# Four attention projections and an attention loop on one core: who normalises, who copies, who adds, and when the parts are loaded

## The chip, the cores and the metric

The kernel runs on one NeuronCore of a Trainium2 chip. The metric is the device time of one execution in microseconds (us). TensorE (PE) does the matmuls, VectorE (DVE), ScalarE (ACT) and GpSimd (POOL) the element-wise work, and SyncE (SP) issues the transfers of the stages that matter here.

## The reference

A decoder of four layers works on x, 32 sequences of 128 tokens of 128 features (float32). Each layer is

```
x = x + xattn_n(layernorm(x), ctx, ctx)      # 16 heads of 8 features, softmax over 128 keys
x = x + ffn_n(layernorm(x))                  # four different mixtures of experts
```

with one context `ctx` (32 x 128 x 128) for all four. Layer 0's attention is causal, layer 2's takes a mask, layers 1 and 3 have none; layer 3 turns queries and keys by a rotary embedding.

```
q, k, v = layernorm(x) @ Wq + bq, ctx @ Wk + bk, ctx @ Wv + bv
out = softmax(q k^T * scale (+ mask)) v;   x = x + out @ Wo + bo
```

## The kernel before

x stays in SBUF (`x_sb`) as 32 tiles of 128 tokens (NT = 32), in 8 groups of four (NG = 8, GT = 4, GN = 512 columns). The layers follow each other as blocks of code; a block ends when all its engines have ended, SP's queue included, and only then does the next begin. Two blocks of each layer matter here, and one more.

**`project`**. DVE finishes the layernorm's statistics (`ln_vector`, L84 to L94). Then, group by group: normalise four tiles into `xn`, transpose them on PE (L427), copy the bank to `xnT`, multiply by Wq on PE (L434), copy with the bias to `c.qT` (the trace calls it `v_sb`). In layers 0 to 2 DVE normalises (L350) and ACT does both copies (L400, L404). In layer 3 ACT normalises (L392) and copies to `xnT`, and DVE applies the rotation (L218, L220, L363). In layers 0 and 1 two of the eight context groups (`Context`: a matmul for keys, four for values, and ACT's two copies) are also projected here, ahead of the queries; the other six were done in an earlier block.

**Parts ("thirds")**. The scores are bf16 matmuls on three bf16 parts of each float32 query and key. POOL splits a group of 512 columns in a job of four operations (`thirds_first`, `thirds_rest`: L263, L265, L271, L273) into `gates`. SP stores the job to DRAM (L281, 384 KB), waits until it is stored and loads it back in the layout of the matmuls, four transfers of 256 KB (L293), into rings `t_q` and `t_k` of three groups. There are 16 jobs in a layer. Four are made in `project` (keys 0 and 1, queries 0 and 1, in that order), the other twelve in the attention: one before its loop, then half a job in each of the loop's first 22 iterations. In the attention SP stores keys and queries of a group and then issues all eight loads, once the group three before has left the ring (`st_psum`).

**`attend`** is a software pipeline over the 32 tiles. In iteration i PE computes the scores of tile i, and the turned scores of tile i-2; DVE takes the maxima of tile i (L619, four operations), adds the attention's result to x (L631) and takes its statistics (L633) for tile i-6, and divides by the softmax's sum (L642, L646) for tile i-3; ACT takes four exponentials (L661) of tile i-2, copies the weighted values (L673) of tile i-3, and two small tiles (L683, L689); POOL splits the maxima (L706, L708), spreads the values (L719), does its half job of thirds, and once in four iterations adds the output bias to four tiles of x (L732). PE's two last steps of a tile wait for `x_ready`, since `y` and `back` share a bank:

```
                    dve.wait_ge(y_psum, t + 1)
                    dve.wait_ge(bo_added, t // GT + 1)
                    nc.vector.tensor_tensor(c.x[:, t, :], c.x[:, t, :], y, ALU.add).then_inc(x_ready, 1)
```

**`ffn0`'s experts** (242 to 353 us) are a block between layer 0's attention and layer 1's projections, in which POOL has little to do.

Of the kernel before, what the change touches and what calls it, by code (L numbers as in the profile page):

```python
# [13 lines left out]
F32 = mybir.dt.float32  # L14
# [21 lines left out]
EARLY = NG - 2  # L36
SUMS = 4
# [174 lines left out]

def turn(nc, c, n, rot, banks):
# [20 lines left out]

class Thirds:
# [3 lines left out]
    RING, OPS = 3, 4  # L239
    SLOTS = (((0, 0), (0, 1), (1, 2), (1, 2)), ((0, 2), (1, 2), (0, 0), (1, 1)))  # L240
    EARLY = 4

    def __init__(self, nc, c, layer, own):
        self.layer = layer
        self.jobs = [(self.KEY, 0), (self.KEY, 1), (self.QUERY, 0), (self.QUERY, 1)]
        self.jobs += [(side, g) for g in range(2, NG) for side in (self.KEY, self.QUERY)]
# [5 lines left out]
        spare = c.gates.rearrange("p t e -> p (t e)")  # L252
        self.pieces = spare[:, 0:3 * GN].bitcast(BF16).rearrange("p (b s n) -> p b s n", b=2, s=3)
        self.rest = spare[:, 3 * GN:4 * GN]


def thirds_first(nc, c, s, pool, n):

    side, g = s.jobs[n]
    whole = (c.qT, c.keys[s.layer])[side][:, g * GN:(g + 1) * GN]  # L260
    if n >= 2:
        pool.wait_ge(s.stored[n % 2], 16 * (n // 2))
    nc.gpsimd.tensor_copy(s.pieces[:, n % 2, 0, :], whole).then_inc(s.made, 1)  # L263
    pool.wait_ge(s.made, s.OPS * n + 1)
    nc.gpsimd.tensor_tensor(s.rest, whole, s.pieces[:, n % 2, 0, :], ALU.subtract).then_inc(s.made, 1)  # L265


def thirds_rest(nc, c, s, pool, n):

    pool.wait_ge(s.made, s.OPS * n + 2)  # L270
    nc.gpsimd.tensor_copy(s.pieces[:, n % 2, 1, :], s.rest).then_inc(s.made, 1)  # L271
    pool.wait_ge(s.made, s.OPS * n + 3)
    nc.gpsimd.tensor_tensor(s.pieces[:, n % 2, 2, :], s.rest, s.pieces[:, n % 2, 1, :],  # L273
                            ALU.subtract).then_inc(s.made, 1)


def thirds_store(nc, c, s, sp, n):

    side, g = s.jobs[n]
    sp.wait_ge(s.made, s.OPS * (n + 1))  # L280
# [3 lines left out]
def thirds_load(nc, c, s, sp, n, turned_jobs=None):  # L284

    side, g = s.jobs[n]
    sp.wait_ge(s.stored[n % 2], 16 * (n // 2 + 1))
    if g >= s.RING:
        sp.wait_ge(turned_jobs, 4 * GT * (g - s.RING + 1))
    parts = c.thirds[side][g].rearrange("s m j n -> m s (j n)")  # L290
    for k, (a, b) in enumerate(s.SLOTS[side]):
        pair = parts[:, a:b + 1:b - a] if b > a else parts[:, a:a + 1].to_broadcast([32, 2, 4 * GN])
        sp.dma_start(s.rings[side][k::4, g % s.RING].rearrange("p a j n -> p a (j n)"), pair  # L293
                     ).then_inc(s.landed[side][g % s.RING], 16)


def project(nc, c, layer, own):
# [5 lines left out]
    (xn_ready, xt_psum, xt_ready, q_psum, q_ready, turned, shift_ready, bv_wide, bv_psum) = semaphores(  # L303
        nc, c, pre, "xn xtp xt qp q turned shift bvw bvp")
# [6 lines left out]
    with ExitStack() as inner, nc.Block() as block:  # L311
        xn, xnT = scratch(nc, inner, pre, dict(xn=([P, 2, GT, P], F32), xnT=([P, 2, GN], F32)))
        if rope:
            rot, shift = scratch(nc, inner, pre, dict(rot=([P, 2, GN], F32), shift=([P, NT], F32)))
# [7 lines left out]

        @block.sync
        def _(sp):
            thirds_store(nc, c, thirds, sp, 0)
            thirds_store(nc, c, thirds, sp, 1)
            thirds_load(nc, c, thirds, sp, 0)
            thirds_load(nc, c, thirds, sp, 1)
            for n in range(2, thirds.EARLY):
                thirds_store(nc, c, thirds, sp, n)  # L330
                thirds_load(nc, c, thirds, sp, n)

        @block.gpsimd
        def _(pool):
            for n in range(thirds.EARLY):
                if n >= 2:
                    pool.wait_ge(q_ready, n - 1)
                thirds_first(nc, c, thirds, pool, n)
                thirds_rest(nc, c, thirds, pool, n)

        @block.vector
        def _(dve):
            ln_vector(nc, c, dve, ln)

            def normalize(g):
                if g >= 2:
                    dve.wait_ge(xt_psum, g - 1)
                for j in range(GT):
                    t = g * GT + j
                    last = nc.vector.tensor_scalar(xn[:, g % 2, j, :], c.x[:, t, :], c.mv[:, t, 0:1],  # L350
                                                   c.rstd[:, t:t + 1], ALU.subtract, ALU.mult)
                last.then_inc(xn_ready, 1)

            if rope:
                nc.vector.scalar_tensor_tensor(shift[:], c.mv[:, :, 0], -1.0, c.rstd[:], ALU.mult, ALU.mult
                                               ).then_inc(shift_ready, 1)
                for g in range(NG):
                    dve.wait_ge(q_psum, g + 1)
                    if g:
                        dve.wait_ge(q_ready, g)  # L360
                    turn(nc, c, 0, rot, (q_bank[g % 2], other_bank[g % 2])).then_inc(turned, 1)
                    dve.wait_ge(turned, g + 1)
# [1800 lines left out]
```

## Time and profile before

| | us |
|---|---|
| median of 3 runs | 1383.31 (1378.03 to 1389.75) |
| the profiled execution's own time | 1372.67 |
| its span | 1370.9 |
| DVE, ACT, POOL busy | 883.1, 662.9, 545.5 |
| PE busy, mean granted clock | 1057.7, 0.856 |

The profiled execution is 10.6 us faster than the median, and 1.8 us of its time lies outside the span. In the profile a busy PE is not a PE at its peak, because the ends of pipelined matmuls are modelled. The stages begin and end at these times of the span: the projections of layers 0 to 3 take 24.8 to 54.6, 356.1 to 384.6, 711.4 to 741.3 and 960.8 to 991.4; each one's attention follows at once, to 210.6, 515.7, 924 and 1121.5.

### The profile page before, as it was taken

Reading aid. Unit: us, or ns where it says so; the run is one execution under the profiler, and the core shown is the slowest. Engines: PE = TensorE matmul, PEld = TensorE weight load, DVE = VectorE, ACT = ScalarE, POOL = GpSimd, SP = SyncE. Lnnn points to the kernel's source line nnn. Section 1 sums busy time; section 2 is a strip of 40 time slices with the busy share of each in tenths; the row PEclk is TensorE's granted clock in tenths of the full one; section 3 lists DMA queues with packets and bytes.
Section 4 is the critical chain, followed back from the end, with each engine's and each line's share of the span. In section 5 each row is a group of like instructions: output and inputs, shape, how many; then the busy total and the mean of one; then the engine's idle time right before and its main releaser. Section 6 shows DMA issues by size and latency. Waiting matters only on the chain. (4 is left out here: it accounts for less than half of the span.)

```text
span 1370.9 us, 45252 instructions
## 1 busy us (share of the span) xinstructions
PE 1057.7 (77%) x17759; PEld 805.2 (59%) x17759; DVE 883.1 (64%) x2194; ACT 662.9 (48%) x1633; POOL 545.5 (40%) x997
## 2 busy tenths in 40 slices
PE   5698897999769997799807999984689974776640
PEld 4377786566447776489803777763368764444430
DVE  5677776555849886643364566757679857973325
ACT  4366575222448785166602455552558774442210
POOL 2566420100457620442164455210577410367860
PEclk9799999999969998899956899997789985885555
DMA  7654401910346503033215443201556421503338
GB/s 227 191 174 150 151 5 35 311 37 1 108 161 219 196 4 140 27 95 87 73 42 193 147 133 127 77 3 62 170 182 200 134 60 49 215 13 53 51 38 306
DMA packets 116638, 159.28 MB, mean 116 GB/s; under 512 B 15632, under 2 KB 93520, under 8 KB 115664
## 3 DMA queue, kind: packets, MB, share of 16 engines
q1 hardware_dynamic: 108240, 146.97, 32.4%
q0 software_dynamic: 8192, 9.45, 3.5%
q8 instruction: 144, 2.36, 0.7%
q14 instruction: 62, 0.51, 0.1%
HBM read 106.76 MB, written 49.59 MB: 114 GB/s over the span
## 5 line engine op out<-in xcount | busy, mean ns | idle before, releaser
L619 DVE TENSOR_REDUCE a_m<-psum 128x4 f32<-128x512 f32 x512 | 328.7, 683 | 138.2 <-PE psum L517 65.5
L661 ACT ACTIVATE a_pt<-psum 128x512 f32<-128x512 f32 x512 | 294.2, 601 | 164.7 <-PE psum L550 160.9
L509 PE MATMUL psum<-t_q,t_k 32*128 32x128 bf16 x4096 | 173.6, 221 | 6.7 <-ACT a_pt L661 3.4
L509 PEld LDWEIGHTS psum<-t_q,t_k 32*128 32x128 bf16 x4096 | 124.5, 95 | 55.4 <-issue 33.6
L559 PE MATMUL psum<-a_pt,v_x 128*32 128x128 f32 x4096 | 146.5, 282 | 6.3 <-issue 5.3
L502 PE MATMUL psum<-t_k,t_q 32*128 32x128 bf16 x2048 | 117.1, 226 | 34.6 <-PEq L311 20.6
L559 PEld LDWEIGHTS psum<-a_pt,v_x 128*32 128x32 f32 x4096 | 108.5, 112 | 23.1 <-issue 9.6
L706 POOL CAST max_parts<-a_m 128x16 bf16<-128x16 f32 x128 | 25.2, 197 | 233.5 <-DVE a_m L619 233.4
L550 PE MATMUL psum<-a_mt,minus_sb 32*128 32x128 bf16 x2048 | 107.7, 220 | 2.4 <-issue 2.1
L502 PEld LDWEIGHTS psum<-t_k,t_q 32*128 32x128 bf16 x2048 | 75.0, 93 | 38.9 <-issue 25.5
L550 PEld LDWEIGHTS psum<-a_mt,minus_sb 32*128 32x128 bf16 x2048 | 78.8, 96 | 17.1 <-issue 4.3
L517 PE MATMUL psum<-mask_sb,ident_rows 32*128 32x512 bf16 x1024 | 86.0, 394 | 0.0
L273 POOL TENSOR_TENSOR gates<-gates 128x512 bf16<-128x512 f32 x64 | 74.2, 1160 | 5.2
L190 PE MATMUL psum<-ctx_T,w_attn 128*128 128x512 f32 x64 | 44.6, 787 | 34.4 <-PEq L1212 9.2
L427 PE MATMUL psum<-ident_sb,p_xn 128*128 128x128 f32 x128 | 22.8, 308 | 59.5 <-DVE p_xn L350 49.9
L1421 ACT ACTIVATE e_h<-psum,e_w 128x128 f32<-128x128 f32 x192 | 54.8, 369 | 28.4 <-PE psum L1390 28.4
L427 PEld LDWEIGHTS psum<-ident_sb,p_xn 128*128 128x128 f32 x128 | 16.9, 158 | 78.2 <-DVE p_xn L350 61.0
L683 ACT ACTIVATE a_mt<-psum 128x128 bf16<-128x128 bf16 x128 | 34.9, 272 | 56.2 <-PE psum L583 56.0
L1846 DVE TENSOR_SCALAR x_ys<-psum,x_rows 64x128 f32<-64x128 f32 x64 | 22.4, 350 | 56.9 <-DMA sum_rows<-x_ys,w_sumidx 38.9
L1349 POOL DMA_INDIRECT v_sb<-slots_y,w_slot x32 | 30.5, 954 | 69.6 <-DMA slots_y<-e_y 60.5
L263 POOL CAST gates<-k_T 128x512 bf16<-128x512 f32 x24 | 14.6, 610 | 107.9 <-POOLq L64 53.5
L673 ACT ACTIVATE a_pvs<-psum 128x256 f32<-128x256 f32 x128 | 49.0, 383 | 16.8 <-PE psum L559 16.6
(282 smaller groups left out, 2580.4 us busy)
## 6 DMA issues: line engine op xcount, KB each, us to landing
t_k<-thirds SPq DMA_DIRECT2D x128, 256.0 KB, 3.8
t_q<-thirds SPq DMA_DIRECT2D x128, 256.0 KB, 4.1
thirds<-gates SPq DMA_DIRECT2D x64, 384.0 KB, 3.2
sum_rows<-zero_row SPq DMA_DIRECT2D x1, 8448.0 KB, 30.7
end_sums<-sum_rows SPq DMA_DIRECT2D x16, 512.0 KB, 10.4
w_up<-in_f_up SPq DMA_DIRECT2D x1, 4096.0 KB, 16.6
slots_x<-zero_row SPq DMA_DIRECT2D x2, 1536.0 KB, 9.9
e_xb<-slots_x SPq DMA_DIRECT2D x48, 64.0 KB
```

The lines of the kernel that those rows point to most:

```text
L190: last = nc.tensor.matmul(k_bank, s.wk, src, start=True, stop=True)
L273: nc.gpsimd.tensor_tensor(s.pieces[:, n % 2, 2, :], s.rest, s.pieces[:, n % 2, 1, :], ALU.subtract).then_inc(s.made, 1)
L427: last = nc.tensor.transpose(xt_bank[i % 2][:, j * P:(j + 1) * P], xn[:, i % 2, j, :], c.ident[:])
L502: return nc.tensor.matmul(score_bank[job % 3][:, j * P:(j + 1) * P], queries[r, g % 3, 0, j, within(t)], keys[r, g % 3, 0, j, within(t)], ...
L509: nc.tensor.matmul(turned_bank[job % 3][:, j * P:(j + 1) * P], keys[r, g % 3, half, j, within(t)], queries[r, g % 3, half, j, within(t)], ...
L517: return nc.tensor.matmul(bank, c.ident_rows[r, s, :], c.mask[r, side, s].rearrange("p h k -> p (h k)"), start=False, stop=stop)
L550: last = nc.tensor.matmul(turned_bank[(4 * st + n) % 3][:, j * P:(j + 1) * P], c.minus[r, j, :], mt[r, st % 2, :], start=False, stop=j == 3)
L559: last = nc.tensor.matmul(pv[32 * g:32 * g + 32, f, :], c.vx[:, t % 2, h, :], pt[:, t % 2, h, :], start=odd == 0, stop=odd == 1)
L619: nc.vector.reduce_max(m[:, t % 2, 4 * r:4 * r + 4], score_bank[job % 3].rearrange("p (h k) -> p h k", h=4), AX).then_inc(maxed, 1)
L661: nc.scalar.activation(pt[:, t % 2, 4 * r:4 * r + 4, :].rearrange("p h q -> p (h q)"), turned_bank[job % 3], ACT.Exp, scale=scale).then_in ...
L673: nc.scalar.activation(pvs[:, t % 2], pv, ACT.Identity).then_inc(pv_ready, 1)
L1421: last = nc.scalar.activation(h[:, b % HB, k * P:(k + 1) * P], h_bank[b % 2][:, k * P:(k + 1) * P], ACT.Gelu, bias=w1[:, b % WB, FF + k:FF ...
```

## The change

1. **Projections, layers 0 to 2**: ACT normalises, as in layer 3; DVE does both copies. In layer 3 DVE takes the first two copies to `xnT` from ACT. In all layers DVE computes `shift` first, and POOL waits for it (`shift_ready`) before it begins its parts.
2. **Contexts of layers 0 and 1**: DVE copies them (`context_copies`), one group ahead of the queries and one beside them (LATE = 5). Layer 0's masks are converted between the groups.
3. **Jobs of thirds**: `project` makes keys 0, queries 0, keys 1, and loads only group 0; the rest is loaded in the attention. Layer 1's keys 0 to 5 are split and stored in `ffn0`, and `project` loads keys 0 and 1 and makes only queries 0. In the attention each job has a start of its own (`LATER`), some two to four iterations later than before.
4. **Loads spaced**: each of a group's eight loads waits for a `st_psum` half a tile further than the one before, from the ring's fourth group on.
5. **The attention's result**: ACT copies `y` from PSUM to `ys`, POOL adds `ys` to x, DVE takes the statistics one iteration later. PE waits for `y_kept` instead of `x_ready`.

```diff
+    RING, FIRST_KEYS = 3, (0, 6, 0, 0)
+    BOTH = ((QUERY, 1, 0), (KEY, 2, 1), (QUERY, 2, 2), (KEY, 3, 4), (QUERY, 3, 6), (KEY, 4, 8), (QUERY, 4, 10),
+            (KEY, 5, 12), (QUERY, 5, 14), (KEY, 6, 16), (QUERY, 6, 18), (KEY, 7, 20), (QUERY, 7, 22))
+    LATER = (BOTH, ((QUERY, 1, 0), (QUERY, 2, 2), (QUERY, 3, 4), (QUERY, 4, 7), (QUERY, 5, 11), (KEY, 6, 13),
+                    (QUERY, 6, 15), (KEY, 7, 19), (QUERY, 7, 21)), BOTH, BOTH)
...
     for k, (a, b) in enumerate(s.SLOTS[side]):
+        if turned_jobs is not None:
+            sp.wait_ge(turned_jobs, free + 2 * k)
...
         def _(pool):
-            for n in range(thirds.EARLY):
-                if n >= 2:
-                    pool.wait_ge(q_ready, n - 1)
-                thirds_first(nc, c, thirds, pool, n)
-                thirds_rest(nc, c, thirds, pool, n)
+            pool.wait_ge(shift_ready, 1)
+            for n in range(thirds.early):
+                side, g = thirds.jobs[n]
+                if side == thirds.QUERY:
+                    pool.wait_ge(q_ready, g + 1)
+                for k in range(thirds.OPS):
+                    third_step(nc, c, thirds, pool, n, k)
...
+            def transposed(g):
+                dve.wait_ge(xt_psum, g + 1)
                 if g >= 2:
+                    dve.wait_ge(q_psum, g - 1)
+                nc.vector.tensor_copy(xnT[:, g % 2, :], xt_bank[g % 2]).then_inc(xt_vector, 1)
+
+            def queries(g):
+                dve.wait_ge(q_psum, g + 1)
+                nc.vector.tensor_scalar(c.qT[:, cols(g)], q_bank[g % 2], bias, None, ALU.add).then_inc(q_ready, 1)
...
@@ attend, scalar
+                if live(i - 6):
+                    t = i - 6
+                    act.wait_ge(y_psum, t + 1)
+                    act.wait_ge(n_ready, min(t + 3, NT))
+                    if t >= 1:
+                        act.wait_ge(x_ready, t)
+                    nc.scalar.activation(ys[:, 0, :], y, ACT.Identity).then_inc(y_kept, 1)
@@ attend, gpsimd
+                if live(i - 6):
+                    t = i - 6
+                    pool.wait_ge(y_kept, t + 1)
+                    pool.wait_ge(bo_added, t // GT + 1)
+                    nc.gpsimd.tensor_tensor(c.x[:, t, :], c.x[:, t, :], ys[:, 0, :], ALU.add).then_inc(x_ready, 1)
```

## Rows read from the trace of the kernel before

**Rows 1.** Stages: us, busy us of PE, PEld, DVE, ACT, POOL; PE clock, DMA share, GB/s
```profile
24.80:54.60 29.80, 18.75 (x74) 10.69 (x74) 23.74 (x51) 14.12 (x23) 13.97 (x16) 0.84 0.57 183
54.60:210.60 156.00, 136.30 (x4288) 111.98 (x4288) 112.10 (x254) 93.43 (x225) 75.55 (x184) 0.94 0.36 118
384.60:515.70 131.10, 117.86 (x3264) 95.53 (x3264) 109.06 (x258) 93.85 (x226) 75.41 (x184) 0.92 0.43 140
741.30:921.50 180.20, 175.63 (x4283) 133.17 (x4283) 111.28 (x249) 92.47 (x223) 75.75 (x184) 0.94 0.31 103
```
**Rows 2.** Timeline of SP's queue, the ends of the projections: start, us, what
```profile
46.39 0.59 SPq L281 DMA_DIRECT2D thirds<-gates  x1
51.48 2.51 SPq L293 DMA_DIRECT2D t_q<-thirds  x4
...
738.24 2.51 SPq L293 DMA_DIRECT2D t_q<-thirds  x4
```
**Rows 3.** Timeline of DVE, layer 0's projection, and the same L94 in another block
```profile
27.57 1.03 DVE L94 TENSOR_TENSOR ln_rstd<-ln_newt,ln_rstd 128x32 f32<-128x32 f32 x1
28.64 16.39 DVE L350 TENSOR_SCALAR p_xn<-x_sb,mean_var,ln_rstd 128x128 f32<-128x128 f32 x32
45.69 2.76 DVE L1911 TENSOR_SCALAR mask_sb<-last_values 128x512 bf16<-128x512 uint8 x8
...
926.92 0.19 DVE L94 TENSOR_TENSOR ln_rstd<-ln_newt,ln_rstd 128x32 f32<-128x32 f32 x1
```
**Rows 4.** The line L350 in all layers: ns min/median/max, first and last start
```profile
L350 DVE TENSOR_SCALAR p_xn<-x_sb,mean_var,ln_rstd x96: 331/336/1323, 28.6 to 732.7; 128x128 f32<-128x128 f32 x96
```
**Rows 5.** Timeline of layer 3's projection: ACT's normalising, DVE's last rotation
```profile
968.82 1.64 ACT L392 ACTIVATE p_xn<-x_sb,p_shift,ln_rstd 128x128 f32<-128x128 f32 x4
...
990.13 0.69 DVE L363 TENSOR_TENSOR v_sb<-p_rot 128x512 f32<-128x512 f32 x1
```
**Rows 6.** Timeline of POOL: first operation of two thirds jobs that follow each other
```profile
35.71 0.61 POOL L263 CAST gates<-v_sb 128x512 bf16<-128x512 f32 x1 [3.47 <-ACT v_sb L404]
...
39.40 0.61 POOL L263 CAST gates<-v_sb 128x512 bf16<-128x512 f32 x1
```
**Rows 7.** DMA issues: count, KB each, median us from issue to landing
```profile
t_q<-thirds SPq DMA_DIRECT2D x128, 256.0 KB, 4.1
```
**Rows 8.** Timelines of DVE, ACT, PE, POOL: one tile of layer 1's attention
```profile
415.59 0.28 DVE L631 TENSOR_TENSOR x_sb<-x_sb,psum 128x128 f32<-128x128 f32 x1
...
418.98 0.28 DVE L631 TENSOR_TENSOR x_sb<-x_sb,psum 128x128 f32<-128x128 f32 x1
...
415.43 0.38 ACT L673 ACTIVATE a_pvs<-psum 128x256 f32<-128x256 f32 x1
416.17 0.60 ACT L661 ACTIVATE a_pt<-psum 128x512 f32<-128x512 f32 x1 [0.36 <-PE psum L550]
...
416.07 0.23 PE L583 MATMUL psum<-ident_bf,max_parts 128*128 128x128 bf16 x1
...
417.44 0.20 POOL L706 CAST max_parts<-a_m 128x16 bf16<-128x16 f32 x1 [0.75 <-DVE a_m L619]
...
420.05 1.27 POOL L732 TENSOR_TENSOR x_sb<-x_sb,b_rows 128x512 f32<-128x512 f32 x1
421.26 0.20 POOL L706 CAST max_parts<-a_m 128x16 bf16<-128x16 f32 x1
```
**Rows 9.** PE's weight loads, timeline of layer 1's attention: the longest stall
```profile
451.39 0.09 PEld L509 LDWEIGHTS psum<-t_q,t_k 32*128 32x128 bf16 x1 [2.22 <-issue]
```
**Rows 10.** Waits of PE's weight loads, layer 0, 70 to 156 us: total, times, longest
```profile
PEld psum L509 <- issue: 7.2, 25, 1.2
PEld psum L515 <- issue: 5.2, 6, 1.8
```
**Rows 11.** The same waits, layer 0, 172 to 200 us
```profile
PEld psum L509 <- issue: 1.9, 8, 0.5
```
**Rows 12.** The same waits, layer 1's attention
```profile
PEld psum L583 <- POOL max_parts L708: 2.8, 1, 2.8
```

More of the change, by code:

```diff
@@ L268, in thirds_rest, with number @@
[L268 to L274, printed above, removed]
+        self.pieces, self.rest = third_pieces(c.gates.rearrange("p t e -> p (t e)"))
+    def number(self, side, g):
+        return self.jobs.index((side, g))
@@ new lines, with __init__, third_step @@
+class FirstKeys:
+    def __init__(self, nc, c, layer, space):
+        self.jobs = [(Thirds.KEY, g) for g in range(Thirds.FIRST_KEYS[layer])]
+        self.sources = (None, c.keys[layer])
+        self.made, *self.stored = semaphores(nc, c, f"f{layer}", "made st0 st1")
+        self.pieces, self.rest = third_pieces(space)
+def third_step(nc, c, s, pool, n, k):
+    side, g = s.jobs[n]
+    whole = s.sources[side][:, g * GN:(g + 1) * GN]
+    if k == 0:
+        if n >= 2:
+            pool.wait_ge(s.stored[n % 2], 16 * (n // 2))
+        nc.gpsimd.tensor_copy(s.pieces[:, n % 2, 0, :], whole).then_inc(s.made, 1)
+    else:
+        pool.wait_ge(s.made, 4 * n + k)
+    if k == 1:
+        nc.gpsimd.tensor_tensor(s.rest, whole, s.pieces[:, n % 2, 0, :], ALU.subtract).then_inc(s.made, 1)
+    if k == 2:
+        nc.gpsimd.tensor_copy(s.pieces[:, n % 2, 1, :], s.rest).then_inc(s.made, 1)
+    if k == 3:
+        nc.gpsimd.tensor_tensor(s.pieces[:, n % 2, 2, :], s.rest, s.pieces[:, n % 2, 1, :],
+                                ALU.subtract).then_inc(s.made, 1)
@@ L294, in thirds_load, with first_keys_sync @@
                      ).then_inc(s.landed[side][g % s.RING], 16)
+def first_keys_sync(nc, c, s, sp):
+    for n in range(len(s.jobs)):
+        thirds_store(nc, c, s, sp, n)
+    for n in (len(s.jobs) - 2, len(s.jobs) - 1):
+        thirds_stored(s, sp, n)
 def project(nc, c, layer, own):
@@ L354, in _ @@
[L354 to L362, printed above, removed]
-                    nc.vector.tensor_tensor(c.qT[:, cols(g)], rot[:, 0], rot[:, 1], ALU.add).then_inc(q_ready, 1)
-            else:
-                for g in range(NG):
-                    normalize(g)
@@ L380, in _ @@
             load_table(nc, c, ACT.Exp)
-            if layer < 2:
-                for g in range(NG - EARLY):
-                    context_scalar(nc, c, keys, act, g)
             def normalize(g):
@@ L418, in _ @@
             if layer < 2:
-                for g in range(NG - EARLY):
-                    context_tensor(nc, c, keys, pe, g)
+                context_tensor(nc, c, keys, pe, 0)
             for i in range(NG + 1):
@@ L1044, in gated_mlp @@
             hm=([P, 2, NT], F32)))
+        split = FirstKeys(nc, c, 1, c.values[3].rearrange("p t f -> p (t f)"))
         @block.sync
@@ L1074, in _ @@
                                         ALU.subtract).then_inc(parts_ready, 1)
+                if 1 <= g <= len(split.jobs):
+                    for k in range(Thirds.OPS):
+                        third_step(nc, c, split, pool, g - 1, k)
         @block.tensor
```

207 lines of the change are left out of this document (115 added, 92 removed).

## The prediction, as it was put on record

> **What bounds the kernel now.** I read the stages first, then for each stage what ends it, and last the inside of one tile.
>
> The windows by stage [rows 1] give each projection about 30 us and the attentions 131 to 180. They show two kinds of time. In layer 0's projection no engine is full: PE is busy 18.8 of 29.8 us, DVE 23.7, ACT 14.1. In layer 2's attention PE is busy 175.6 of 180.2 us, so there nothing that DVE, ACT or POOL does can matter.
>
> SP's timeline shows what ends a projection. In layer 0 its last four loads, for queries 1, are issued from 51.48 to 53.99 us; they waited from 46.39 for the store ahead of them [rows 2]. In layer 2 the last issue ends at 740.75, half a microsecond before the block. Layer 1 ends in the same way at 384.09. The projections of layers 0 to 2 are therefore bounded by a chain: normalise, transpose, copy, multiply, copy, split on POOL, store, load. The first link is slow: DVE's 32 normalising operations last 16.39 us, 512 ns each [rows 3], though the median of that line is 336 ns and its maximum 1323 [rows 4]. The long ones lie where POOL splits keys. The layernorm's own chain suffers in the same way: L94 takes 1.03 us there and 0.19 in a block where POOL is idle [rows 3]. Layer 3 is different. ACT normalises there already, and the last thing is DVE's rotation, which ends at 990.82 [rows 5], beside SP's last issue.
>
> In the attentions of layers 1 and 3 PE sets the pace with 3.31 us a tile where nothing disturbs it, but DVE needs 3.39 (from one add to the next, without a gap) [rows 8]. The mean over a layer is 3.68 and 3.64 (from the first to the last L683), so some 11 us a layer are ramp and disturbances. Disturbances are gaps of PE in the middle of a run of matmuls, with no releaser; the longest is 2.22 us [rows 9]. In layer 0, while parts are loaded, they come to about 17.2 us from 70 to 156 us (four more lines of this kind sum to 4.8) [rows 10]; of these some 5 are the regular 0.2 us of each tile. That leaves 0.57 us a tile. From 172 to 200, without loads, 1.1 us are left over seven tiles, 0.16 a tile [rows 11]. I read them as PE's instructions coming late when data transfers fill the DMA engines.
>
> **Part by part.** All sums are against the profiled execution of 1372.67 us (span 1370.9 and 1.8 around it); the median is 10.6 above it.
>
> *Projections.* POOL waits for `shift`, so the layernorm's chain loses its slow operations and gains one of 0.2: about 1.8 us off, xn can begin 2.0 after the block's start. ACT needs 1.64 us a group [rows 5], 13.1 for eight, and the last group's way out is about 3.1 (transposes 0.7, copy 0.7, matmul 1.0, copy 0.7). DVE's copies are of a new kind, 128x512 float32 from PSUM. Bounds: 0.60 (ACT's copy of that shape) and 0.75 (DVE's rotation with a table). I take 0.69 [rows 5], sixteen in a layer: 11 us, within ACT's 13.1.
> - Layer 0. DVE also gets four context copies (2.8), the masks (2.76, as before [rows 3]) and 0.9 of small copies: 17.5 us of work from 27.5 on, with about 1 us of waits: 46. SP's chain: queries 0 ready at 32.5, a job of 3.69 [rows 6] to 36.2, 5.1 until stored (46.39 to 51.48 [rows 2]), 2.5 of issue: 43.8. DVE ends it, at 46 instead of 54: 8 us.
> - Layer 1. No keys are split: 356.1 + 2.0 + 13.1 + 3.1 = 374.3 instead of 384.1: 9.8 us. The 22 us of splitting go to `ffn0`, where POOL is busy 9.5 of 111 us and PE 109; DVE's work there reads PSUM. Nothing, with up to 3 us if `gates` parts come late behind a job.
> - Layer 2. Keys 0 occupy POOL until 717.2, queries 0 are ready near 720.6 with PE at half clock, made at 724.3, loads issued by 731.9; ACT's chain says 730. 740.75 - 731.6 = 9.2 us.
> - Layer 3. DVE's eight rotations of 2.25 us stay the end, now behind a first query that comes 1.6 us earlier and two more copies: 1 us.
> Together 28 us; bounds 24 and 32.
>
> *Start of the attentions.* Queries 1 are now split there, but only one job (3.69) precedes the first maxima instead of one and a half. PE waits 2.8 us for these in layer 1 [rows 12], 2.9 in layer 3 and 1.1 in layer 0; each may lose 1.75 (L0: 1.1). Keys 1 and queries 1 are loaded in the attention: stored and issued in two rounds of about 6 us, landed 16 us after its start; tile 4 begins after 20. I take 3.5 us; bounds 0 and 15, the upper if PE's clock, at half speed for the first 14 to 21 us of each attention, stays up.
>
> *Loads.* Half of the rate of disturbances goes at best: 0.41 us a tile in layer 0's 25 loading tiles (10), and 6 each in layers 1 and 3. But only layer 1 is really spaced. In the others keys and queries of a group are made so late that their thresholds have passed, and four loads go together, instead of eight. I take a third of 22: 7.5 us; bounds -3 (more fetches touched) and 18. A rule speaks against this part. The Trainium skill, Runtime: NRT & Kernel Launch, Instruction fetch mechanics, calls the fetch at a block's boundary mostly hidden, and DMA: Bandwidth & Descriptors, Queues, rings and completion order, lets each DMA engine go round-robin between its queues, packet by packet, so that a long queue of data would not hold a fetch longer than a short one. Rows 9 contradict the first; on the second no row decides.
>
> *Steady tiles.* DVE loses 0.31 of 3.39 us, and PE's 3.31 becomes the pace: 0.3 us a layer, nothing more. ACT's copy of 128x128 costs 0.16 to 0.28 (the pitch and duration of its neighbours), and comes ahead of L673. That ends at 415.81 and PE's L583 takes it up at 416.07 [rows 8]: a margin of 0.26 for 0.16 to 0.28. Behind the new waits (DVE's L646 of an iteration ago, POOL's last add) stand ACT's exponentials; both come 0.8 us or more in time. Cost 0 to 0.1 a tile of layers 1 and 3: I take 1.5 us, bounds 0 and 6. POOL's add is a new shape; a quarter of L732's 1.27, or 0.45 at most: I take 0.33. POOL's tile is then 2.61 (417.44 to 420.05) + 0.33 + 1.21/4 [rows 8] = 3.24 of 3.31 in layer 3: it fits, barely. A late iteration has about 1.5 us before PE feels it.
>
> The Trainium skill, Perfetto Trace Analysis, Optimizing Scalar/DVE Operations, warns that moving work between GPSIMD and DVE might not help, as they share a port. Here rows 3 and 4 agree where DVE's operands lie in SBUF, which is why normalising moves to ACT; of the attention's DVE work only L633 reads SBUF alone, and by that rule the move costs nothing visible.
>
> *Tail.* After the last tile, copy, add and a semaphore stand where one add of 0.28 stood: 0.7 us, four times: 3 us more.
>
> Sum: 28 + 3.5 + 7.5 - 1.5 - 3 = 34.5. 1383 - 35 = 1348.
>
> **Rivals.**
> - *Spacing gives nothing* and the start stays cold: 28 - 4.5 = 23.5 us, 1360. For it: bursts of four loads in three layers. Against: stalls follow the loads. It is what the round-robin of the Trainium skill, DMA: Bandwidth & Descriptors, Queues, rings and completion order, would give.
> - *PE stays warm*: with 3 us instead of 6 between projection and attention PE may keep full clock, and stalls go by two thirds: 28 + 15 + 15 - 4.5 = 54, 1330. Against: in layer 3 PE rests only about 4 us before the attention and is cold all the same.
> - *Late parts make it slower.* Queries of groups 3 to 7 are made 2 to 4 tiles later. Ready at the end of iteration 4g-5, stored 3.2 to 5.1 us on, issued 2.5, landed 4.1 [rows 7]: 9.8 to 11.7 us, against four tiles, 13.2 in layer 3 and 16 in layer 0. Margin 1.5 to 6 us at PE's first L502 of each fourth tile. Were POOL so full that jobs slip by another 5 us, ten boundaries in layers 0 and 3 would cost 3 to 5 us each, 40, and it ends at 1388. It decides from 3.5 us a boundary. POOL's 98% in layer 3 speaks for it, its 1.5 us of slack at layer 0's pace against.
> - *DVE doesn't become faster by it*: POOL's splitting blocks the copies from PSUM as it did the normalising. Then layers 0 and 2 keep 3 us each: 1354, inside the range.
>
> **How the numbers follow.** The forecast has 0.57, no gain from spacing 0.20, warm PE 0.10, blocked copies 0.05, late parts 0.05, and 0.03 stays for what I don't see. 1% is 13.8 us, about what a measurement of this kernel can tell from no change. Faster 0.86, within 0.09, slower 0.05. The range goes from the warm case to the bound where spacing, start and tiles all disappoint (24 - 3 - 6 = 15): 1328 to 1368.
>
> **What would show it.** Projections near 21, 18.5, 20.5 and 29.5 us. L350 gone, DVE's copies 0.6 to 0.75. Layer 1's DVE with gaps at 3.31 a tile. PE's unexplained gaps in layer 0 down to 0.4 a tile. POOL's add near 0.33. It is wrong if PE waits at the first scores of a fourth tile, if ACT's exponentials wait for POOL, or if `ffn0` grows.

## The result, and the profile after

The changed kernel takes 1369.47 us (median of 12 runs, 1364.23 to 1374.92) against 1383.21 (12 runs, 1378.03 to 1391.76): ratio 0.9915, 95% interval 0.9886 to 0.9943. It is 12 to 14 us faster, where I predicted 35; the time lies just above the range. The profiled executions hide even that: 1374.92 after, 1372.67 before, as the first lies 5 us above its median and the second 10.5 below. So the two traces are read stage by stage, sizes are taken from medians, and some 16 us of what the traces differ by is scatter between executions.

One edit of the changed kernel is not in the list of changes, and the argument hangs on it. In the attention the kernel before issues two stores of parts (keys, then queries of a group) and then eight loads. The changed kernel issues store, four loads, store, four loads. I call the first SP's old order and the second the split order.

Windows of the changed kernel (columns as in [rows 1]): layer 0's projection and attention, then the other three projections.

```profile
24.30:49.90 25.60, 20.29 (x74) 12.05 (x74) 20.68 (x40) 14.38 (x35) 10.88 (x12) 0.82 0.37 118
49.90:212.40 162.50, 140.00 (x4288) 115.06 (x4288) 104.31 (x230) 98.11 (x258) 93.12 (x220) 0.91 0.42 128
...
356.04:375.68 19.64, 17.86 (x68) 9.75 (x68) 15.40 (x27) 14.20 (x35) 3.55 (x5) 0.87 0.54 181
708.42:726.86 18.44, 13.10 (x48) 6.73 (x48) 12.36 (x23) 14.28 (x35) 10.56 (x13) 0.79 0.39 128
950.49:977.79 27.30, 19.67 (x64) 10.10 (x64) 19.93 (x33) 17.74 (x41) 11.72 (x12) 0.86 0.33 106
```

From stage start to stage start they last 25.7, 19.6, 18.4 and 27.3 us, against 29.9, 28.6, 30.0 and 30.7: 28.2 us less, and 28 were predicted. The attentions gave it back. From the first to the last copy of `mt` (L683, now L753), so without ramps, before:

```profile
62.23:201.73 139.50, 124.98 (x4080) 103.31 (x4078) 103.34 (x233) 87.94 (x212) 68.36 (x175) 0.96 0.38 126
392.32:506.35 114.03, 108.09 (x3104) 88.81 (x3102) 99.44 (x232) 87.78 (x212) 68.22 (x175) 0.94 0.47 152
753.21:913.31 160.10, 159.09 (x4080) 123.62 (x4078) 104.77 (x234) 88.16 (x213) 67.18 (x173) 0.97 0.32 106
999.13:1112.01 112.88, 107.30 (x3104) 88.18 (x3102) 99.40 (x232) 87.86 (x212) 68.15 (x175) 0.95 0.47 154
```

and after:

```profile
56.53:201.00 144.47, 128.77 (x4080) 106.55 (x4078) 96.15 (x206) 90.85 (x239) 84.72 (x207) 0.93 0.45 137
381.48:500.89 119.41, 112.80 (x3104) 92.48 (x3102) 93.99 (x204) 90.66 (x240) 71.85 (x192) 0.91 0.48 145
741.50:902.17 160.67, 159.65 (x4080) 123.94 (x4078) 96.76 (x206) 90.05 (x240) 82.88 (x204) 0.96 0.38 114
983.59:1112.55 128.96, 113.49 (x3104) 93.01 (x3102) 94.12 (x204) 90.89 (x240) 85.08 (x208) 0.90 0.49 154
```

526.5 us became 553.5: +5.0, +5.4, +0.6 and +16.1. In layer 3 that is waiting and a lower clock: PE is busy for 6.2 us more with the same number of instructions, as its granted clock falls from 0.95 to 0.90. In layers 0 and 1 it is nearly all clock: PE is busy for 3.8 and 4.7 us more, and in these windows its matmuls wait for thirds 1.6 us and not at all. Layer 1's part lies in one place, behind a stall without a releaser (one that the trace gives no engine and no transfer for), as the weight loads and a window show:

```profile
473.04 0.17 PEld L575 LDWEIGHTS psum<-t_q,t_k 32*128 32x128 bf16 x6 [2.70 <-issue]
...
473.70:480.50 6.80, 6.80 (x114) 5.52 (x109) 4.30 (x9) 3.74 (x10) 1.23 (x5) 0.50 0.49 160
```

Such stalls are there before the change too, so the 10 us of layers 0 and 1 may well be scatter; layer 3's 16 need another cause. The ends of the attentions, from the last copy of `mt` on, grew by 0.7 to 0.9 us each, 3.2 in all.

The new operations. By line: busy us, mean ns, idle before; first in layer 0's projection, then over the kernel:

```profile
L455 ACT ACTIVATE p_xn<-x_sb,p_shift,ln_rstd 128x128 f32<-128x128 f32 x32 | 12.7, 484 | 1.1 <-PE psum L480 1.1
L411 DVE TENSOR_SCALAR v_sb<-psum,b_cols 128x512 f32<-128x512 f32 x8 | 5.9, 743 | 1.9 <-PE psum L487 1.9
L407 DVE COPY p_xnT<-psum 128x512 f32<-128x512 f32 x8 | 5.5, 684 | 1.3 <-PE psum L480 1.2
...
L808 POOL TENSOR_TENSOR x_sb<-x_sb,a_ys 128x128 f32<-128x128 f32 x128 | 58.2, 455 | 84.2 <-ACT a_ys L737 83.4
L737 ACT ACTIVATE a_ys<-psum 128x128 f32<-128x128 f32 x128 | 36.2, 283 | 8.7 <-PE psum L675 3.8 <-DVE a_an L709 3.8 <-issue 1.0
```

VectorE's copies from PSUM cost 0.68 and 0.74 us. GpSimd's add costs 455 ns, not 330. The masks became longer beside the splitting (timeline of VectorE, two operations a row):

```profile
37.32 1.96 DVE L1987 TENSOR_SCALAR mask_sb<-last_values 128x512 bf16<-128x512 uint8 x2
45.97 0.75 DVE L1987 TENSOR_SCALAR mask_sb<-last_values 128x512 bf16<-128x512 uint8 x2
```

0.98 us each at first and 0.38 at last; the 0.98 lies where GpSimd splits, the pattern of [rows 3]. All eight take 4.6 us, where I had counted 2.76. That is about half of why layer 0's projection gained 4.2 us and not 8. VectorE ends the stage, as forecast, but at 49.74 and not 46, and between its copies it also waited 4.1 us for PE, where I had allowed 1.

The waits of PE's weight loads in layer 3's attention (total, times, longest):

```profile
PEld psum L568 <- DMA t_q<-thirds: 12.7, 6, 4.8
PEld psum L575 <- issue: 8.4, 35, 0.6
```

In the kernel before no wait of PE for thirds shows in any attention. Between the first and the last copy of `mt` the matmuls themselves wait 11.6 us for them. Tile 8 shows what one costs. Its scores wait 4.82 us for `t_q<-thirds`, to 1012.74. The windows around it, in 2 us steps (the number behind POOL's is the clock):

```profile
1007.00:1009.00 2.00, 1.09 (x15) 0.80 (x14) 1.37 (x4) 1.32 (x4) 1.92 (x4) 1.00 0.86 307
1009.00:1011.00 2.00, 0.00 (x0) 0.00 (x0) 0.00 (x0) 0.00 (x0) 0.74 (x5) 0.64 0.68 232
1011.00:1013.00 2.00, 0.26 (x12) 0.26 (x16) 0.00 (x0) 0.00 (x0) 0.00 (x0) 0.50 0.06 16
1013.00:1015.00 2.00, 2.00 (x50) 1.71 (x41) 1.49 (x3) 1.25 (x3) 1.20 (x2) 0.50 0.01 3
1015.00:1017.00 2.00, 2.00 (x47) 1.51 (x40) 0.39 (x1) 0.56 (x2) 2.00 (x3) 0.65 0.83 299
1017.00:1019.00 2.00, 2.00 (x65) 1.78 (x67) 1.97 (x6) 1.93 (x6) 1.17 (x6) 1.00 0.91 277
```

The clock goes to 0.50, which is 1.2 GHz of 2.4, while PE stands still, and is full again only after 1016: 3 to 4 us of work at half speed follow a wait of 5. The copy of `mt` there comes 9.9 us after the one before it, where 3.3 is the pace.

Why they are late is on SP's timeline of layer 3 (start, us, what):

```profile
987.83 2.53 SPq L332 DMA_DIRECT2D t_q<-thirds  x4
990.40 0.59 SPq L315 DMA_DIRECT2D thirds<-gates  x1
994.93 3.33 SPq L332 DMA_DIRECT2D t_k<-thirds  x4
998.30 0.59 SPq L315 DMA_DIRECT2D thirds<-gates  x1
1003.71 3.06 SPq L332 DMA_DIRECT2D t_q<-thirds  x4
1006.81 0.59 SPq L315 DMA_DIRECT2D thirds<-gates  x1
```

A store, 4.5 to 6.9 us until it has landed, four loads; then the next job. In the kernel before both stores of a group come ahead of the loads:

```profile
995.33 5.60 SPq L281 DMA_DIRECT2D thirds<-gates  x2
1000.99 3.37 SPq L293 DMA_DIRECT2D t_k<-thirds  x4
1004.40 2.53 SPq L293 DMA_DIRECT2D t_q<-thirds  x4
1006.97 8.39 SPq L281 DMA_DIRECT2D thirds<-gates  x2
```

There, on the same timeline of the kernel before, the first store lands while SP waits for GpSimd to make the second job, and the second lands while SP issues the first four loads. Stores of one side now follow each other by 16.4 us (990.40 to 1006.81), and PE needs 13.2 for the four tiles of a group where nothing disturbs it, 14.6 in the mean of this layer before. SP's waits for stored pieces in this attention:

```profile
SPq L332 <- DMA thirds<-gates: 63.6, 14, 6.2
```

The queries of group 2 were asked for 25.9 us after the attention's start (1003.71 against 977.79), before 13 us (1004.40 against about 991.4). In the kernel before SP has no such wait in this attention; it waits 44.6 us for GpSimd's jobs. The queries are late because they are asked for later, not because loads are slower: these land after 3.5 us in the median, against 4.1 [rows 7]. Stores did become slower; they now stand right behind four loads. Between the first and the last copy of `mt` in layer 3 a store lands after 5.5 us in the median, before after 3.8 (that is so in every run below: 5.0 to 5.6 in the eight kernels with the split order, 3.5 to 4.3 in the twelve with the old one). Over the whole kernel the pages have it as well (before and after; KB each, median us from issue to landing):

```profile
thirds<-gates SPq DMA_DIRECT2D x64, 384.0 KB, 3.2
...
thirds<-gates SPq DMA_DIRECT2D x58, 384.0 KB, 4.0
```

And the longest wait has a part of its own: its last load was issued before 1006.8 and had landed only at 1012.7.

Of [rows 9] the like is still there (layer 1, PE's weight loads; 10.0 us before the change):

```profile
PEld psum L575 <- issue: 10.8, 36, 2.7
```

The trace can say what these stalls are, as it also keeps the packets that bring instructions (on the page; packets, MB, share):

```profile
q8 instruction: 144, 2.36, 0.7%
```

That is 16 KB a packet. In the kernel before, the 26 idle stretches of PE's matmuls without a releaser, 22.1 us between the first and the last copies of `mt` of the four attentions, all end 1.2 to 1.6 us after the end of such a packet; so do all 28 (21.3 us) of the changed kernel. A packet comes only once in 4.6 us (115 in 526.5), so this is no coincidence. The stall of [rows 9] ends at 451.39, 1.4 us behind a packet that took from 448.93 to 450.00. My reading of them as instructions that come late holds; that full DMA engines make them late is what the runs with spaced loads bear on.

### The profile page after: what moved, and what is told of

Read it like the earlier page. It is cut to its first block and busy times, and to the rows that moved or that the text cites. A ratio compares the mean times of both kernels' runs of the same rounds, so it can differ in the third digit from the quotient of the medians.

```text
span 1373.1 us, 45494 instructions
## 1 busy us (share of the span) xinstructions
PE 1074.8 (78%) x17751; PEld 819.2 (60%) x17759; DVE 835.1 (61%) x2031; ACT 681.0 (50%) x1799; POOL 603.3 (44%) x1125
## 5 line engine op out<-in xcount | busy, mean ns | idle before, releaser
L575 PE MATMUL psum<-t_q,t_k 32*128 32x128 bf16 x4096 | 178.0, 224 | 8.6 <-issue 5.1
L625 PE MATMUL psum<-a_pt,v_x 128*32 128x128 f32 x4096 | 151.2, 288 | 7.3 <-issue 6.0
L568 PE MATMUL psum<-t_k,t_q 32*128 32x128 bf16 x2048 | 117.0, 228 | 36.5 <-DMA t_q<-thirds 18.7
L625 PEld LDWEIGHTS psum<-a_pt,v_x 128*32 128x32 f32 x4096 | 111.7, 114 | 22.7 <-issue 9.4
L808 POOL TENSOR_TENSOR x_sb<-x_sb,a_ys 128x128 f32<-128x128 f32 x128 | 58.2, 455 | 84.2 <-ACT a_ys L737 83.4
L307 POOL TENSOR_TENSOR gates<-gates 128x512 bf16<-128x512 f32 x58 | 67.4, 1162 | 4.7
L299 POOL CAST gates<-v_sb 128x512 bf16<-128x512 f32 x32 | 19.7, 615 | 100.9 <-DVE v_sb L411 60.9
L753 ACT ACTIVATE a_mt<-psum 128x128 bf16<-128x128 bf16 x128 | 34.8, 272 | 58.4 <-PE psum L649 58.3
L1842 POOL DMA_INDIRECT sum_rows<-x_ys,w_sumidx x32 | 50.7, 1584 | 12.8 <-issue 7.9
```

The source lines that it names most:

```text
L568: return nc.tensor.matmul(score_bank[job % 3][:, j * P:(j + 1) * P], queries[r, g % 3, 0, j, within(t)], keys[r, g % 3, 0, j, within(t)], ...
L575: nc.tensor.matmul(turned_bank[job % 3][:, j * P:(j + 1) * P], keys[r, g % 3, half, j, within(t)], queries[r, g % 3, half, j, within(t)], ...
L625: last = nc.tensor.matmul(pv[32 * g:32 * g + 32, f, :], c.vx[:, t % 2, h, :], pt[:, t % 2, h, :], start=odd == 0, stop=odd == 1)
L808: nc.gpsimd.tensor_tensor(c.x[:, t, :], c.x[:, t, :], ys[:, 0, :], ALU.add).then_inc(x_ready, 1)
L1842: nc.gpsimd.indirect_dma_start(c.sum_rows[:, :], bass.IndirectOffsetOnAxis(ap=c.sum_idx[:, y:y + 1], axis=0), ys[:, y % 2, :], None, compu ...
```

## The experiments

Ratios are to the kernel before, run on the same chip; us worked out from them at its median there. Each is one edit or a few. *Repaired* means that the way of the parts is as in the kernel before (see e6).

| run | base and edit | median us | ratio | 95% |
|---|---|---|---|---|
| e1_pair | changed, SP's old order | 1365.12 | 0.9853 | 0.9796 to 0.9911 |
| e2_dve_adds | changed, VectorE adds | 1366.75 | 0.9867 | 0.9817 to 0.9917 |
| e3_unspaced | changed, no spacing | 1370.13 | 0.9926 | 0.9893 to 0.9959 |
| e17_ones_early | changed, keys 1 and queries 1 in the projection | 1351.75 | 0.9791 | 0.9762 to 0.9820 |
| e10_early_split | e17, all jobs early | 1361.12 | 0.9848 | 0.9823 to 0.9872 |
| e9_repaired_spaced | e10, SP's old order | 1347.14 | 0.9760 | 0.9704 to 0.9815 |
| e12_spaced_again | the same | 1355.16 | 0.9803 | 0.9778 to 0.9829 |
| e6_repaired | e9, no spacing | 1358.57 | 0.9819 | 0.9756 to 0.9882 |
| e13_unspaced_again | the same | 1361.30 | 0.9839 | 0.9805 to 0.9872 |
| e7_repaired_dve | e6, VectorE adds | 1351.55 | 0.9781 | 0.9725 to 0.9837 |
| e11_spaced_dve | e9, VectorE adds | 1350.05 | 0.9765 | 0.9723 to 0.9807 |
| e19_pair_dve | e1, VectorE adds | 1350.97 | 0.9793 | 0.9764 to 0.9821 |
| e4_split | before, SP's new order | 1397.00 | 1.0089 | 1.0054 to 1.0124 |
| e18_split_again | the same | 1394.34 | 1.0092 | 1.0060 to 1.0123 |
| e14_later | before, later jobs | 1381.83 | 0.9976 | 0.9953 to 1.0000 |
| e15_later_split | before, both | 1385.97 | 1.0027 | 0.9998 to 1.0056 |
| e5_part5_only | before, ScalarE copies, GpSimd adds | 1384.16 | 1.0043 | 0.9999 to 1.0086 |
| e16_spacing_only | before, spaced loads | 1375.18 | 0.9943 | 0.9922 to 0.9964 |

**e1: SP's old order.**

```diff
-                    thirds_load(nc, c, thirds, sp, thirds.KEY, g, turned, free)
                     thirds_store(nc, c, thirds, sp, thirds.number(thirds.QUERY, g))
+                thirds_load(nc, c, thirds, sp, thirds.KEY, g, turned, free)
```

> The changed kernel, but in the attentions SP again stores a group's keys and queries one behind the other before it loads either (for groups 2 to 7); spacing and all else as changed. Theory A (the queue: SP now stores, waits 3 to 5 us and loads for each job in turn, 8.3 us a job and 16.6 us a group against PE's 13.2 us of layer 3, so parts come later from group to group): PE's waits for thirds at L568 fall from 16.7 us to under 6, layer 3's attention gets 6 to 12 us shorter, and the kernel stands at 0.981 to 0.986 of the one before, instead of 0.990. Theory B (ScalarE's copy and GpSimd's add of 455 ns fill GpSimd, which makes tiles and splitting late): nothing of that goes, 0.988 to 0.992. Theory D (keys 1 and queries 1 moved into the attention leave a backlog at its start that never goes): the same, 0.988 to 0.992, with the waits of the first boundaries, tiles 4 and 8, as they are.

As theory A has it, in time and in the trace: layer 3 from its first to its last tile 118.6 us instead of 129.0, the waits of PE's matmuls for thirds between them 1.8 us instead of 11.6. It is 20 us faster than the kernel before, so some 8 of the lost ones are back, though its interval overlaps that of the changed kernel.

**e2: VectorE adds again** (`y` from PSUM, ScalarE's and GpSimd's operations out).

> The changed kernel with VectorE adding the attention's result straight from PSUM, as before; ScalarE's copy and GpSimd's add are gone, all else as changed. Theory B: GpSimd gets 14.5 us a layer back, its jobs end earlier, the attentions shrink by 10 to 20 us together, ratio 0.975 to 0.983. Theory A: GpSimd's jobs wait for SP's stores and not for GpSimd, so 3 us at most (the tail), ratio 0.987 to 0.992; where DVE's 3.39 us a tile is the pace again, a layer gives back at most 3 us.

Neither fully. 7 us may be back, more than A allows and less than B wants, and PE still waits 11.0 us for thirds in layer 3: GpSimd's load is not what makes them late.

**e3: no spacing** (thresholds `free + 2 * k` and `free + 8` become `free`).

> The changed kernel with all eight loads of a group started as soon as its buffer is free; the thresholds of 2 jobs between loads and of 8 between keys and queries are 0. Theory C (the thresholds themselves make SP late, as each load waits for a further half tile of PE): ratio 0.975 to 0.985 and layer 1's attention 4 to 8 us shorter. Theory A: the thresholds have passed in layers 0, 2 and 3 when SP comes to them, so only layer 1 could move, ratio 0.987 to 0.993. My prediction (spacing spares PE fetch stalls): slower than the changed kernel by up to 7 us, 0.990 to 0.996.

No difference that can be measured, so C falls, and in the changed kernel the spacing gives nothing. But its trace has only 5.9 us of waits for thirds in layer 3, against 11.6 in the changed kernel and 11.0 in e2, and the time is the same. So these waits differ from one execution or kernel to the next by half, and they alone don't set the time.

**e4 and e18: the split order on the kernel before.**

```diff
-            for n in range(thirds.EARLY, len(thirds.jobs), 2):
+            for n in range(thirds.EARLY, len(thirds.jobs)):
                 thirds_store(nc, c, thirds, sp, n)
-                thirds_store(nc, c, thirds, sp, n + 1)
                 thirds_load(nc, c, thirds, sp, n, st_psum)
-                thirds_load(nc, c, thirds, sp, n + 1, st_psum)
```

> The kernel before with one edit: in the attentions SP stores and loads job by job (store keys, load keys, store queries, load queries) instead of two stores and then eight loads. Theory A: this alone costs time, 8 to 25 us in all, ratio 1.006 to 1.018, with waits of PE for thirds at the first scores of a group where there were none. Theories B, C and D: nothing but noise, ratio 0.998 to 1.003, for the jobs are made two to four tiles earlier here, and keys 1 and queries 1 lie in the projection.

> The kernel before with SP's split order alone, once more (first 1.009, 1.005 to 1.012, while the same with later jobs gave 1.003). If the first number holds: 1.006 to 1.012, and the split order costs by more than late parts. If it was scatter: 1.000 to 1.005, and the split order costs only where jobs also start late.

12 to 13 us slower, twice. But A's sign of it is missing: PE never waits for thirds, though SP's period is as long as in the changed kernel. From group to group its requests for queries in layer 3 are 17 us apart in both, and 14.4 in the kernel before. The difference is the lead: here keys 1 and queries 1 were loaded by the projection. What the traces do show is GpSimd waiting for SP's stores, as it never did before (e18; total, times, longest):

```profile
POOL gates L263 <- DMA thirds<-gates: 20.3, 11, 3.4
```

stores that land after 5.1 and 5.5 us in layer 3 (e4, e18) instead of 3.8, and the clock over the whole run at 0.848 and 0.849 in the median, where the kernel before had 0.853 and 0.855 beside them.

**e5: part 5 alone.**

> The kernel before with part 5 alone: ScalarE copies the attention's result, GpSimd adds it to x, VectorE's statistics come a tile later. Theory B: jobs of GpSimd become late in layers 0 and 3, ratio 1.005 to 1.015. Theory A: GpSimd has room where SP's order leaves its buffers free, ratio 0.999 to 1.004 (tail 3 us, tiles 1.5 us, less 1.2 us from VectorE's 3.39 us a tile).

6 us slower, 0 to 12: a cost, at the edge of what can be told from none.

**e6 and e13: the way of the parts repaired.** Keys 1 and queries 1 are split and stored in the projection, later jobs start two tiles earlier, SP's order is the old one, no spacing.

```diff
-        self.jobs = [(self.QUERY, 0)] if self.first_keys else [(self.KEY, 0), (self.QUERY, 0), (self.KEY, 1)]
+        self.jobs = [(self.QUERY, 0), (self.QUERY, 1)] if self.first_keys else [
+            (self.KEY, 0), (self.QUERY, 0), (self.KEY, 1), (self.QUERY, 1)]
```

> The changed kernel with the way of the parts as it was: keys 1 and queries 1 are split and stored in the projection (their loads are the attention's first), later jobs start two tiles earlier again, SP stores two and loads eight, no thresholds between loads. Projections on ScalarE and VectorE, keys of layer 1 in ffn0, ScalarE's copy and GpSimd's add stay. Theory A with D (the loss of the attentions lies in the order and the start of the parts): no wait of PE for thirds, layer 3 from its first to its last tile 113 to 116 us instead of 129, layer 0 139 to 141, ratio 0.978 to 0.984, with 28 us of projections kept less 4 for tail and tiles. Theory B (the GpSimd add fills GpSimd): layer 3 stays over 118 and layer 0 over 142, ratio 0.984 to 0.990.

> The repaired kernel without spacing once more: 0.980 to 0.984 if spacing is real, 0.976 to 0.980 if the first difference was scatter. PE's idle time without a releaser 22 to 25 us over four attentions in the first case.

22 to 25 us faster than before: e6 within 0.978 to 0.984, e13 within the 0.980 to 0.984 of its expectation. SP now waits for GpSimd's jobs, not for its own stores (layer 3's attention):

```profile
SPq L316 <- POOL gates L308: 37.4, 7, 7.2
SPq L333 <- DMA thirds<-gates: 1.5, 1, 1.5
```

PE's matmuls wait for thirds only at the first tile of layers 1 and 2 (2.7 and 4.7 us). Layer 3 took 118 and 120 us, more than the 113 to 116 that I expected of it, while layer 1 is back at 113.

**e7: the same, VectorE adds.**

> As the repaired kernel, with VectorE adding the attention's result as before too. What is left of the change are the projections and layer 1's keys split in ffn0. If the predicted 28 us of projections are there and the attentions are as before: ratio 0.977 to 0.982. If part 5 pays by itself (VectorE's 3.39 us a tile down to 3.31), this is slower than the repaired kernel by up to 3 us; if ScalarE's copy and GpSimd's add cost as I predicted (1.5 + 3), faster by 4.

This is the projections (with the keys split in `ffn0` and the start of the attentions) by themselves: 30 us, 22 to 38.

**e9 and e12: repaired, with spacing.**

> As the repaired kernel, but the loads keep their thresholds (2 jobs apart, queries 8 behind keys). Now all groups are made early, so the spacing acts in each layer. My prediction's mechanism (spacing spares PE the stalls in which it waits for its instructions): PE's idle time without a releaser falls by 8 us or more over the four attentions (23 to 24 us in the kernel before), 4 to 12 us faster than the repaired kernel. Rival (a fetch is late whenever transfers run, and spaced transfers run for longer): those stalls stay at 20 to 27 us, within 4 us of the repaired kernel or slower.

> The repaired kernel with spacing once more, beside the one without on the same chip. Spacing real: 6 to 11 us faster than without, PE's idle time without a releaser again below 20 us over four attentions. Scatter: within 4 us of it.

11 and 6 us faster in the median than their partners without. PE's idle time with no releaser, summed over the four attentions from first to last tile: 18.5 and 20.5 us, against 23.6 and 26.1 without spacing. So both signs of the prediction's mechanism are there, though the idle time fell by 5 us where I expected 8 or more.

**e16: spacing alone, on the kernel before.**

> The kernel before with the thresholds alone (loads of a group 2 jobs apart, queries 8 jobs behind keys, in all four layers, from the fourth group on). Spacing spares PE's waits for instructions: 5 to 8 us faster, ratio 0.994 to 0.996, as in the two pairs of the repaired kernel. Rival, that its effect there was GpSimd's and the stores' shifted times: 0.998 to 1.003. As predicted at first: 7.5 us, bounds -3 and 18.

8 us faster, 5 to 11, and the idle time with no releaser 19.6 instead of 22.1. The intervals of e9 and e6 overlap, this one excludes 1: the spacing is worth what I predicted, where it can act. The idle time accounts for 2.5 of the 8 us; the traces don't show where the rest comes from.

**e10 and e17: which part of the way counts.** e10 has all jobs early in SP's new order; e17 has only keys 1 and queries 1 back in the projection.

> The changed kernel with the early jobs of the repaired one (keys 1 and queries 1 split and stored in the projection, later jobs two tiles earlier), but with SP's order as changed (store, load, store, load) and the thresholds. If the order of SP is what counts (theory A): PE still waits for thirds in layer 3, its first to last tile stays over 120 us, ratio 0.985 to 0.990. If the late start of the jobs is what counts (theory D): no such waits, ratio 0.975 to 0.981 like the repaired kernel with spacing. Keeping keys before queries with two jobs' head start for GpSimd, I expect between the two: waits gone, 0.978 to 0.984.

> The changed kernel, with keys 1 and queries 1 split and stored in the projection, and nothing else moved: later jobs start where the change puts them, SP's order is split, loads spaced. It lies between the changed kernel (0.9915) and the one with all jobs early (0.9848). If the two jobs left over at an attention's start are what makes parts late: 0.983 to 0.987, PE's waits for thirds in layer 3 gone. If the two tiles by which later jobs start later are it: 0.989 to 0.993, those waits 5 us or more.

e17 says which edit counts: with the two jobs back in the projection the kernel goes from 0.9915 to 0.9791, 17 us and more than I expected, nearly all that was lost, and the two intervals don't meet. It says less of how. PE's waits for thirds in layer 3 fell to 5.2 us and did not go, against my expectation. And its trace (an execution 8 us above its median) has the gain elsewhere: from the first to the last copy of `mt`, layers 0, 1 and 3 read

```profile
56.42:195.06 138.64, 124.57 (x4080) 102.72 (x4080) 96.33 (x206) 90.67 (x240) 83.87 (x206) 0.96 0.42 134
377.71:489.57 111.86, 108.84 (x3104) 89.85 (x3101) 94.50 (x206) 90.30 (x240) 71.66 (x192) 0.94 0.48 148
...
971.66:1097.24 125.58, 114.00 (x3104) 92.98 (x3103) 95.29 (x206) 90.80 (x240) 84.11 (x207) 0.91 0.48 150
```

which is 5.8, 7.6 and 3.4 us less than in the changed kernel. SP in layer 3, whose attention begins near 967:

```profile
961.43 2.77 SPq L316 DMA_DIRECT2D thirds<-gates  x2
987.85 2.78 SPq L333 DMA_DIRECT2D t_q<-thirds  x4
```

Queries 2 are asked for 21 us after the start instead of 25.9. e10, with jobs even earlier, is worse than e17, not better, and outside the range that I expected: at 0.985 it has the time that theory A gave it, but PE's matmuls have no wait for thirds between first and last tile, as theory D had it. That mirrors e4 and e15: in the split order, early jobs cost 8 to 9 us in both kernels.

**e14 and e15: later jobs on the kernel before.**

```diff
-                n = thirds.EARLY + 1 + i // 2
-                if n < len(thirds.jobs):
+                n = thirds.EARLY + 1 + (i - 2) // 2
+                if i >= 2 and n < len(thirds.jobs):
```

> The kernel before, GpSimd starting every job from queries 2 on two tiles later (as the changed kernel does); order of SP, loads, all else as before. If the late start costs by itself (theory D): PE waits for thirds at group boundaries of layer 3, 5 to 15 us in all, ratio 1.004 to 1.012. If it only takes the slack (theory A alone): 0.998 to 1.003.

> The kernel before with both: jobs two tiles later and SP storing and loading job by job. Theory A with D: costs add up to what the changed kernel lost, PE waits for thirds in layer 3, ratio 1.012 to 1.022. If the order of SP alone is what costs: as the split order alone, 1.009. The measured loss of the changed kernel against what its projections gave is 14 to 15 us (ratio 1.011).

Late jobs alone cost nothing, and both together cost less than either ratio that I had expected of e15. Only with the split order do PE's waits for thirds appear, in layers 1 and 3 (GpSimd's and PE's waits in e15):

```profile
POOL gates L263 <- DMA thirds<-gates: 14.0, 8, 3.0
...
PEld psum L500 <- DMA t_q<-thirds: 12.0, 6, 2.8
```

but they are 2 to 3 us each, and the kernel lost 4 us, at most 8: without the two jobs left over at each start this doesn't amount to the loss.

**e11 and e19: VectorE's add with the other repairs.**

> The repaired kernel with spacing, and VectorE adds the attention's result as before. Against the same with ScalarE's copy and GpSimd's add (0.976): if part 5 costs, as the pairs with and without it in the earlier runs gave 3 and 7 us in favour of VectorE, this is the fastest of all, 0.970 to 0.975. If those differences were scatter: 0.974 to 0.978.

> The changed kernel with SP's order as before and VectorE adding the attention's result, jobs still late. If late jobs are harmless with SP's old order, as they were on the kernel before (0.998): as the repaired one with spacing and VectorE's add, 0.974 to 0.979. If part of the loss is that of the late start itself: 0.980 to 0.984.

e19 is at the edge of its first range: with SP's old order, the late jobs and the two left over cost some 4 us (e19 against e11; the intervals overlap). e11 and e9 are the fastest, 27 to 33 us under the kernel before, and beat the changed kernel; among e7, e9, e11, e17 and e19 the measurement can't choose. VectorE's add was 7, 5 and 8 us better in e2, e7 and e19 (against the changed kernel, e6 and e1, by ratio), and e11 was 1 us worse than e9 and 5 better than e12: part 5 costs a few us, as it did alone.

## Why the prediction was wrong, step by step

- *Projections, 28 us*: right in sum (28.2 in the traces, 30 in e7, with the start), and that is in part luck, as errors cancel. Layer 0 gave 4.2 of 8, layer 1 9.0 of 9.8, layer 2 11.6 of 9.2, layer 3 3.4 of 1.
- *Start of the attentions, 3.5 us*: mis-sized. To the first copy of `mt` layers 0, 1 and 3 gained 1.0, 1.9 and 1.9 us, layer 2 lost 2.7, because its queries 0 land after the block has begun (PE's matmuls wait 4.2 us for them): 2.1 in all. I had let the block end with SP's last issue and counted no landing.
- *Spacing, 7.5 us*: the term was right for the mechanism (8 us alone, on the kernel before) and wrong for this kernel. I had written myself that thresholds pass in three layers, and still took a third of the whole. In the changed kernel it is 0 (e3).
- *Steady tiles and tail, 4.5 us*: 6 us alone (e5), 0 to 12. The tail, forecast at 3, was 3.2. The add was 455 ns, not 330.
- *Late parts, given 5%*: the step that failed. I priced one job by itself, from made to landed, 9.8 to 11.7 us against the 13.2 of four tiles, and found a margin. I had [rows 2] with the 5 us between a store and its load, and did not ask what else stands in SP's queue in that time. Each job now holds SP for store, landing and four loads, 8.2 us, two jobs a group, 16.4 against PE's 13.2 to 14.6. So beside the margin there is a rate. The rate alone is not enough: e4 has it, and PE never waits for thirds. With two jobs left over from the projection the queue also starts in arrears, and then there is no lead to use up. I had named the consequence rightly (PE's first scores of a fourth tile) and its cause wrongly: GpSimd's fill. GpSimd isn't full; e2 takes 14.5 us a layer off it and the waits stay. In place of the forecast's nothing the late parts cost 15 to 21 us.
- *Sum*: e7, e16 and e5 give -30.2 - 7.9 + 5.9 = -32 us, and e9 and e12, which have all three parts and no late ones, measured -33 and -27. So the other parts add up nearly as predicted. The changed kernel gained only 12 us by the same measure (its ratio), and the 15 to 21 us between are what the way of the parts takes back. e17 places most of it in the two jobs moved from the projection to the attention; with these left where they are, SP's old order (e1) gives back 8. That the two moved jobs cost this much in the split order is shown. That they do it by PE's waits for thirds is shown for layer 3 alone, and not for the whole amount: e3 and e17 have waits of the same size there (5.9 and 5.2 us), and one is as slow as the changed kernel and the other 17 us faster.

The Trainium skill, DMA: Bandwidth & Descriptors, Two DMAs through the same engine are not ordered, asks that the issuing engine wait for the first transfer's semaphore before it issues one that depends on it. The code does; SP's row above shows what it costs when that engine has only one job in flight: 63.6 us of waiting in one attention. With both stores ahead of the wait, SP waited for stores not at all in the same attention before the change, and 1.5 us in e6.

Open stays why the split order costs the kernel before 12 us with early jobs and 4 with late ones. GpSimd's waits for stores (20.3, 19.2 and 14.0 us in e18, e4 and e15; 34.6 in e10, 5.3 in e17) go the same way as the times in each kernel, and behind each such wait stand the maxima that PE needs; but PE's own waits for those are at most 4.4 us longer (10.4 in e18, 6.7 in e4, 6.0 before), e12 with 18.7 us is no slower than e17, and no run here separates them from the clock.

## What to carry to other kernels

When work is moved, write out the whole period of every in-order queue that it passes, all jobs of one period with their waits, and hold it against the pace of the consumer; the latency of one job says nothing about that. A queue that stores, waits and loads keeps up better with the next store in front of the wait. And leave no job over for the stage in which the queue has the least slack.

## What the runs showed of the hardware

A wait of PE of about 5 us cost 3 to 4 us of half-speed work behind it; over layer 3, 11.6 us of waits (of its matmuls) for thirds came with 6.2 us more of busy time. PE's stalls without a releaser, 22 to 26 us over four attentions where loads aren't spaced, are waits for instructions: they end 1.2 to 1.6 us behind a 16 KB packet of instructions, 26 of 26 in the kernel before. The Trainium skill, Runtime: NRT & Kernel Launch, Instruction fetch mechanics, calls the cost of crossing a block of instructions mostly hidden; this trace does not agree, with 22.1 us. Spacing transfers of 256 KB by two jobs of PE took 2.5 to 5.6 us from these stalls. Stores of 384 KB issued right behind four loads landed after 5.0 to 5.6 us in layer 3's attention (medians of eight traces), and after 3.5 to 4.3 where two stores come ahead of the loads (twelve traces). VectorE's mask operations (uint8 to bf16, all in SBUF) took 0.98 us each beside GpSimd's splitting and 0.38 without.
